# Six butterfly additions and four splits of W2 go from GpSimd to VectorE

### What does this kernel compute?

```python
x = _layernorm(x + _L0_attn_ref(x, ...))   # gated linear recurrence: a*h + u, per channel
x = _layernorm(x + _L0_ffn_ref(x, ...))    # 8 experts, top 2 by softmax router, plus shared and core paths
x = _layernorm(x + _L1_attn_ref(x, ...))   # linear attention with decay, elu(z)+1 on q and k
x = _layernorm(x + _L1_ffn_ref(x, ...))    # below

def _L1_ffn_ref(x, W1, W2, W3):
    hidden = jax.nn.silu(x @ W1.T) * (x @ W3.T)     # 1024 wide
    hidden = fwht(hidden)                           # Walsh-Hadamard, log2(1024) = 10 butterfly steps
    return hidden @ W2.T
```

### What was edited?

VectorE's program gets the two functions `butterflies` and `split_low`, word for word except for the engine, and their calls are put between its other operations. The calls leave GpSimd's program. Around them, some operations of VectorE change places: `attention_decays` goes to the start, `router_bias` ahead of the copy of x1, `combine(0, 0)` to `combine(0, 2)` ahead of `ln1_end(1)`, `routing(1, 3)` ahead of `ln2(0)`, `combine(1, 0)` ahead of `queries(0)`, and others as the diff shows. TensorE's and ScalarE's programs stay.

```diff
--- before.py
+++ after.py
@@ -1067,6 +1067,21 @@
                 ln_apply(3, h, out_tok[h][:], out_from[h], out_ready[h])
 
 
+            def butterflies(step, minus):
+
+                span = (1 << step) * D
+                src, dst = (t.rearrange("p (g two m) -> p g two m", two=2, m=span)
+                            for t in ((w2_sums[:], w[:, W2:W2_END]) if step % 2 else (w[:, W2:W2_END], w2_sums[:])))
+                if step == 0:
+                    dve.wait_ge(w2_loaded.sem, 16)
+                else:
+                    dve.wait_ge(butterfly.sem, butterfly.nth(2 * step - 1))
+                dve.tensor_tensor(dst[:, :, minus, :], src[:, :, 0, :], src[:, :, 1, :], ALU.subtract if minus else ALU.add).then_inc(butterfly.sem, 1)
+
+            def split_low(q):
+                dve.wait_ge(w2_high.sem, w2_high.nth(q))
+                dve.tensor_tensor(w2_parts[1][:, piece(q)], w2_sums[:, piece(q)], w2_parts[0][:, piece(q)], ALU.subtract).then_inc(w2_low.sem, 1)
+
             count = [0]
 
             def link(ins):
@@ -1101,6 +1116,7 @@
                 link(dve.tensor_tensor(bias_r[:, :], row[:, 2 * D:2 * D + E], cst[:, C_COST:C_COST + E], ALU.subtract))
 
 
+            attention_decays()
             decay_step(0, 0)
             decay_step(0, 1)
             square(0)
@@ -1112,47 +1128,56 @@
             decay_step(1, 0)
             decay_step(1, 1)
             ln1(0)
+            gated_x(1)
             square(1)
+            ln1_end(0)
             gate_w(1)
-            ln1_end(0)
+            router_bias()
             copy(x1_t[0], x1_turn[0], x1_copied[0])
-            gated_x(1)
-            attention_decays()
-            router_bias()
             step_input(1)
-
             routing(0, 0)
             scans(1)
+            butterflies(0, 0)
             states(1)
             for i in range(1, 5):
                 routing(0, i)
-            ln1(1)
+            butterflies(0, 1)
             routing(0, 5)
             combine(0, 0)
+            ln1(1)
+            combine(0, 1)
+            combine(0, 2)
             ln1_end(1)
-            for i in range(1, 9):
+            butterflies(1, 0)
+            combine(0, 3)
+            combine(0, 4)
+            butterflies(1, 1)
+            for i in range(5, 9):
                 combine(0, i)
             for i in range(3):
                 routing(1, i)
-
             ln2_sum(0)
+            routing(1, 3)
             ln2(0)
-            routing(1, 3)
             ln2_end(0)
             routing(1, 4)
             copy(x2_t[0], x2_turn[0], x2_copied[0])
+            butterflies(2, 0)
+            butterflies(2, 1)
             routing(1, 5)
             keys(0)
             cut(0, q_low, q_exp, q_min)
             key_sums(0)
+            combine(1, 0)
             queries(0)
-            combine(1, 0)
             combine(1, 1)
+            split_low(0)
+            inverses(0)
             values(0)
-            inverses(0)
             combine(1, 2)
             attend(0)
             combine(1, 3)
+            split_low(1)
             combine(1, 4)
             ln3(0)
             combine(1, 5)
@@ -1160,34 +1185,36 @@
             ln3_end(0)
             combine(1, 7)
             combine(1, 8)
-
             ffn_gate(0, 0)
             ln2_sum(1)
             ffn_end(0, 0)
             ln2(1)
             ffn_gate(0, 1)
+            ln2_end(1)
             ffn_end(0, 1)
-            ln2_end(1)
+            split_low(2)
             for i in range(2, 5):
                 ffn(0, i)
             keys(1)
+            key_sums(1)
             cut(1, q_low, q_exp, q_min)
-            key_sums(1)
             queries(1)
             values(1)
             inverses(1)
             ffn(0, 5)
             attend(1)
+            split_low(3)
             ffn(0, 6)
             ln3(1)
+            ffn(0, 7)
             ln3_end(1)
-            ffn(0, 7)
-            for i in range(3):
+            for i in range(5):
                 ffn(1, i)
             ln4(0)
+            ffn(1, 5)
             ln4_end(0)
-            for i in range(3, 8):
-                ffn(1, i)
+            ffn(1, 6)
+            ffn(1, 7)
             ln4(1)
             ln4_end(1)
 
@@ -1201,21 +1228,6 @@
             def x1_plus_bias(h):
                 pool.wait_ge(x1_ready[h].sem, x1_ready[h].nth())
                 pool.tensor_tensor(x1_bias[h][:], x1_tok[h][:], bias_uc[:], ALU.add).then_inc(x1_biased[h].sem, 1)
-
...
 
             def numerator(h):
                 pool.wait_ge(q_ready[h].sem, q_ready[h].nth())
@@ -1245,23 +1257,13 @@
             pool.tensor_scalar(sw2_tenth[:], w[:, SW2:SW2 + L], 0.1, None, ALU.mult).then_inc(sw2_ready.sem, 1)
             rstd(0, 0)
             output_bias()
-            butterflies(0, 0)
-            butterflies(0, 1)
             rstd(0, 1)
-            butterflies(1, 0)
             x1_plus_bias(0)
             x1_plus_bias(1)
-            butterflies(1, 1)
-            butterflies(2, 0)
             rstd(1, 0)
-            butterflies(2, 1)
-            split_low(0)
-            split_low(1)
             numerator(0)
             rstd(2, 0)
             rstd(1, 1)
-            split_low(2)
-            split_low(3)
             numerator(1)
             rstd(2, 1)
             rstd(3, 0)
```

More of the change, by code:

```diff
@@ L1203, in x1_plus_bias @@
                 pool.tensor_tensor(x1_bias[h][:], x1_tok[h][:], bias_uc[:], ALU.add).then_inc(x1_biased[h].sem, 1)
[L1205 to L1218, removed]
             def numerator(h):
```

### What does the profiler show before the change?

The page is one execution under the profiler, slowest core; times in us unless marked ns, Lnnn a source line. Parts: engine busy times, 40 slices in busy tenths (PEclk is TensorE's granted clock), DMA queues, the critical chain, the costliest instruction groups (busy, mean ns, idle before and its releaser), DMA issues.

```text
span 98.0 us, 1579 instructions; the slowest of 8 cores (93.8 to 98.0 us)
## 1 busy us (share of the span) xinstructions
PE 79.7 (81%) x544; PEld 72.1 (74%) x544; DVE 61.8 (63%) x192; ACT 45.9 (47%) x122; POOL 30.8 (31%) x35
## 2 busy tenths in 40 slices
PE   6287999796166699999389689999699999999930
PEld 2077989676056599999279568989699888999920
DVE  0841486559998921368976984828779733567441
ACT  6963998837005406679679004154331324312530
POOL 7600004025944999201902811204700220020000
PEclk9999999999975556999999999999999999999997
DMA  1799999999999800000000000000000000001001
GB/s 19 125 209 273 275 292 179 220 329 305 317 355 331 368 20 0 0 0 7 0 0 0 0 0 0 0 7 3 0 0 0 0 0 7 0 0 54 0 0 54
DMA packets 3161, 9.18 MB, mean 94 GB/s; under 512 B 457, under 2 KB 1490, under 8 KB 2642
## 3 DMA queue, kind: packets, MB, share of 16 engines
q1 hardware_dynamic: 3154, 9.09, 31.7%
HBM read 8.83 MB, written 0.26 MB: 93 GB/s over the span
## 4 chain that ended last, share of the span: by engine, by line
PE 41%; DVE 29%; DMA 12%; SPq 6%; issue 4%; ACT 4%; POOL 1%; DVEq 0%
PE bank L493 12%; DMA rows_sb<-in_rows 12%; PE bank L505 7%; PE bank L406 6%; SPq L237 4%; DVE x_tok L897 4%; PE bank L447 3%; PE bank L381 3%; DVE routing L926 2%; DVE routing L928 2%; DVE one_less_gates L952 2%; PE bank L480 2%; DVE k_state L992 2%; PE bank L337 1%; PE bank L295 1%
## 5 line engine op out<-in xcount | busy, mean ns | idle before, releaser
L713 ACT ACTIVATE expert_hidden<-bank,vectors_sb 128x128 f32<-128x128 f32 x42 | 13.1, 372 | 7.0 <-PE bank L381 6.7
L381 PE MATMUL bank<-gelu_h,weights_sb 128*128 128x128 f32 x84 | 14.2, 307 | 2.4 <-ACT expert_hidden L713 2.4
L493 PE MATMUL bank<-x_turned,weights_sb 128*128 128x128 f32 x128 | 16.0, 276 | 0.0
L493 PEld LDWEIGHTS bank<-x_turned,weights_sb 128*128 128x128 f32 x128 | 15.5, 192 | 0.4 <-ACT x_turned L653 0.2
L406 PE MATMUL bank<-weights_sb,expert_hidden 128*128 128x128 f32 x80 | 13.6, 308 | 2.1 <-DVE mixture L962 2.1
L381 PEld LDWEIGHTS bank<-gelu_h,weights_sb 128*128 128x128 f32 x84 | 12.6, 216 | 3.2 <-ACT expert_hidden L713 2.9
L406 PEld LDWEIGHTS bank<-weights_sb,expert_hidden 128*128 128x128 f32 x80 | 12.1, 219 | 2.8 <-issue 1.5
L1199 POOL TENSOR_TENSOR ln_rstd<-ln_rstd,neg_half 128x1 f32<-128x1 f32 x7 | 3.9, 561 | 26.8 <-DVE ln_rstd L893 26.8
L1214 POOL TENSOR_TENSOR w_sums<-weights_sb 128x1024 f32<-128x1024 f32 x4 | 9.6, 2400 | 2.1 <-DMA weights_sb<-in_weights 2.0
L279 PEld LDWEIGHTS bank<-x_turned,weights_sb 128*128 128x128 f32 x32 | 6.2, 292 | 4.7 <-DMA x_turned<-in_x_t 4.0
L741 ACT ACTIVATE expert_hidden<-bank 128x128 f32<-128x128 f32 x16 | 4.3, 276 | 10.9 <-PE bank L493 10.8
(11 more groups left out here) (153 smaller groups left out, 134.8 us busy)
## 6 DMA issues: line engine op xcount, KB each, us to landing
weights_sb<-in_weights SPq DMA_DIRECT2D x4, 1024.0 KB, 21.3
weights_sb<-in_weights SPq DMA_DIRECT2D x2, 768.0 KB, 13.3
weights_sb<-in_weights SPq DMA_DIRECT2D x2, 512.0 KB, 9.5
weights_sb<-in_weights SPq DMA_DIRECT2D x1, 384.0 KB, 17.6
consts_sb<-in_consts SPq DMA_DIRECT2D x1, 268.0 KB, 6.6
weights_sb<-in_weights SPq DMA_DIRECT2D x1, 264.0 KB, 10.1
rows_sb<-in_rows SPq DMA_DIRECT2D x1, 260.0 KB, 13.2
weights_sb<-in_weights SPq DMA_DIRECT2D x2, 128.0 KB, 3.9
```

Of the source, the lines that this page charges most:

```text
L381: pe.matmul(first_bank[n][:, 0:P], w[:, col:col + P], h_gelu[h][:], start=True, stop=True).then_inc(hid_z[h].sem, 1)
L493: last = pe.matmul(in_ring(h, j)[:, g * P:(g + 1) * P], w[:, col:col + P], x3_t[h][:, kt, :], start=kt == 0, stop=kt == CT - 1)
L713: act.activation(hid[h][:, t, :], first_bank[h * NT + t][:, 0:P], ACT.Gelu, bias=b).then_inc(hid_ready[h].sem, 1)
```

### How fast was the old version?

| | |
|---|---|
| measured time, median of 3 | 97.05 us (97.02 to 98.62) |
| span of the profiled execution (slowest core, core 1) | 98.0 us |
| spans of the 8 cores | 93.8 to 98.0 us |
| mean granted TensorE clock, core 1 | 0.941 |
| TensorE busy | 79.7 us (81%), 544 products |
| VectorE busy | 61.8 us (63%), 192 instructions |
| ScalarE busy | 45.9 us (47%), 122 instructions |
| GpSimd busy | 30.8 us (31%), 35 instructions |
| chain that ended last | TensorE 41%, VectorE 29%, DMA 12% |
| bytes read from HBM | 8.83 MB |

### Faster or slower?

Run time went down by 6.9%.

The changed kernel took 90.81 us (90.38 to 90.89, four runs); the kernel before 97.75 us in the runs beside it (97.02 to 98.62, four in all). The ratio is 0.931, with a 95% interval of 0.925 to 0.937: 7% faster. Ratios here, and those of the experiments, compare undisturbed executions only, and the table's row of the six spare additions takes its undisturbed cores 0 to 3 only, so a median in microseconds may lie above what its ratio says.

The account below looks back on a forecast made before the run. VectorE was taken to pace TensorE between 23 and 57 us, with TensorE busy throughout after 70 us. Sum: 97.05 - 3 - 1.4 - 1.5 + 0.3 = 91.4 us, range 89.0 to 94.4.

Parts of the forecast that it names:

- The main cause: VectorE's small operations beside GpSimd's long ones wait their turn at SBUF; the change frees about 10 us of VectorE's time.
- The work added: Ten operations moved to VectorE add 10 us there: 1.2 us for an addition of 1024 columns, 0.7 us for a split.
- The first stretch: Up to the first mixture: three VectorE stalls of about 2 us go, two additions come; 3 us won.
- the late copy: Copy of x1, now behind the router's bias, starts 3 us later, mostly hidden in a 2.26 us wait; costs 0.3 us.
- The stalled x_tok: Second layer norm's output, stalled on VectorE, makes TensorE wait 1.82 us; 1.4 us of it goes.
- The stretch behind it: Layer norm and the attention behind it: some 1.5 us more goes; stalled scans and products there counted 1.4 us.
- The other side: TensorE idles 3.6 us from 18 us, its clock stays at half longer, two additions delay the keys: 97.5 us.

### Why was the prediction right, and where it was off?

**The main cause, right.** The prediction read VectorE's long small operations as turns taken with GpSimd at SBUF, so that moving GpSimd's ten long operations to VectorE would free more of VectorE than they cost. That is the cause of the 7%: with six additions of the butterflies' size put back on GpSimd whose sums nobody uses, the changed kernel's ratio to before went from 0.931 to 1.056; a single one, right ahead of the second layer norm's `x_tok` (its output), stretched that operation from 0.41 to 2.42 us on every core and cost 3% of the kernel. The order of VectorE's operations is not the cause: with the new order alone the kernel was 2.9% slower (99.94 us), with the move alone 6% faster (ratio 0.940). The prediction put the stalls at about 10 us of VectorE's time; they were 12 to 13 us. The Trainium skill, page "SBUF — State Buffer", section "Who interferes with whom", says that VectorE and GpSimd share one port pair under an exclusive lock, held for a whole instruction. The trace agrees: two of VectorE's 128x8 operations lasted 2.31 and 2.29 us beside additions of 2.34 and 2.35 us.

**The clock, not the cause.** Core 1, the slowest before, had a granted clock of 0.50 from 30 to 36 us and was 3.2 us behind the median core (98.0 against 94.8 us). But cores 3 and 5 of the same execution had a mean granted clock of 0.992 and 0.990, as high as after (0.981 to 0.999), and still lasted 93.8 and 94.8 us, against a median of 87.5 us after.

**The work added, right.** The prediction took 1.2 us for a butterfly and 0.7 us for a split on VectorE from the row of a 128x256 addition (0.42 us). They measured 1.20 to 1.28 us and 0.68 us. They lie where VectorE had time, and TensorE hardly waits for VectorE at all: from 27 to 57 us of the slowest core after, no wait is longer than 0.43 us.

**The first stretch, too small.** The prediction expected 3 us up to the first mixture of the experts, less 0.3 us for the late copy, so 2.7 us. The median core was 4.4 us earlier at the turning of the second half's first layer norm: 1.5 us up to the core product, and 2.9 us between the two. The step that failed is "with TensorE's wait for the core weights at 27.12 us unchanged": the median start of that product moved from 27.1 to 25.6 us. The prediction's rows came from one core, where W2 landed late enough for GpSimd's first additions to meet the routing. On four of the eight cores they met the scans, and on two of these the sum of state and x as well, which TensorE needs. The timeline of VectorE in the kernel before, core 3:

```profile
20.20 2.92 DVE L882 TENSOR_TENSOR_SCAN state<-decay_a,state,step_input 128x128 f32<-128x128 f32 x2
23.15 2.38 DVE L887 TENSOR_TENSOR x_plus_state<-state,x_turned 128x256 f32<-128x256 f32 x1
```

Of TensorE on that core:

```profile
25.59 0.44 PE L331 MATMUL bank<-consts_sb,x_plus_state 128*128 128x128 f32 x2 [2.78 <-DVE x_plus_state L887]
```

There TensorE waited 2.78 us for two stalled operations, and then not at all for the weights ahead of the core product. On the other four cores it did wait 2.3 to 3.4 us ahead of that product, as the prediction said, so there the earlier start points to earlier weights. Between 30 and 36 us the DMA engines were busy 54% of the time in the profiled execution before, 40% in that after (mean of the cores), so before the loads ended some 0.8 us later (0.14 of 6 us). In the profiled executions of the six variants run beside them it was 38 to 42%, so the one of before stands out. With only the new order the loads were as early as after (39%), and the core product still started at 27.1 us, so the stalls can hold it there by themselves. How the 1.5 us divide between stalls and transfers stays open.

Nor do the 2.9 us behind the core product come from the missing stalls alone. Between that product and the turning lay 7.6 us before, 6.1 us with the new order alone, 5.7 us with the move alone and 4.7 us with both.

**The stalled x_tok, right in size, in part by luck.** The prediction saw TensorE wait 1.82 us for the stalled output of the second layer norm and took 1.4 us of it as won; the median core won 1.4 us between the turning of the first layer norm (half 1) and that of the second (half 0). But with the move alone it was 2.0 us (11.3 to 9.3 us), and the new order took 0.6 us of it back, which the prediction did not count. One reading behind it was wrong: the 0.54 us that it gives for the same `x_tok` without a stall are those of a layer norm with its source in PSUM; the one from SBUF takes 0.41 us.

**The stretch behind it, right in sum, loose in its parts.** For the layer norm and the attention the prediction expected 1.5 us; 0.6 us came up to the third layer norm of half 0, and 0.8 to 0.9 us at the second half's `x_tok`, 1.4 to 1.5 us in all. The prediction counted 1.4 us of stalled scans and products there, and nothing for that second `x_tok`. With the splits alone back on GpSimd the kernel was slower by 0.033 of the time before, 3.3 us, near half of what the whole change brought. On GpSimd they meet the keys' scans (1.80 against 0.73 us) and an `x_tok` (1.34 against 0.41 us) on every core; these two make 2.0 us of VectorE's time, and what makes up the rest is not shown.

**The late copy, right as far as it goes.** The prediction let the copy of x1 wait behind the router's bias and counted 0.3 us. TensorE did wait 2.67 us for it on the slowest core (0.7 to 2.9 us over the cores), and with the copy put ahead again the lowest run was 90.24 us against 90.38 us: that wait is mostly hidden, as on most cores the core product waits for its weights after it. A cost of some tenths is not excluded.

**The other side did not come.** The prediction's strongest way to a slower kernel was that the early idle time sets TensorE's clock to half (1.2 of 2.4 GHz) for long, and that the two additions ahead of the keys delay them in full. On core 1 after, where TensorE waited 2.88 us for the copy, the mean granted clock from 20 to 25 us was 0.66, and 1.00 from 25 us on; on core 7 it was 1.00 up to 85 us. The stretch at half clock seems to have cost nothing: core 1's core product started at 26.34 us, those of cores 3, 5 and 7, which waited 0.5 to 1.5 us for it at full clock, at 26.2 to 26.7 us. The two additions ahead of the keys ran from 42.47 to 44.82 us on core 7, beside the 24 products of TensorE that started at 42.61 us, and TensorE did not wait behind them. The prediction's sum was 91.4 us and the result 90.81 us.

### What carries over to other kernels?

Where small VectorE operations show durations close to those of a GpSimd instruction beside them, read them as waits, and ask what the kernel gains if the GpSimd work moves to VectorE: here ten operations of 10 us on VectorE came over from GpSimd, and VectorE's busy time fell by 2.9 us. An engine that looks free is no free place for streaming work if it shares its way to SBUF with the engine that paces the kernel. Look at several cores before you price a stall: on the four cores where GpSimd's first addition started at 20.3 to 21.1 us it hit the scans, on the four where it started at 22.5 to 23.2 us it hit the routing.

### What did the runs show of the hardware?

- Not every VectorE operation waits beside a GpSimd addition. The timeline of VectorE in the kernel before, core 1, around GpSimd additions that run without a gap from 23.24 to 28.11 us and again from 31.28 to 39.89 us:

```profile
25.87 0.16 DVE L927 TENSOR_REDUCE routing_scalars<-routing 128x1 f32<-128x8 f32 x1
26.07 2.07 DVE L928 TENSOR_SCALAR routing<-consts_sb,routing_scalars 128x8 f32<-128x8 f32 x1
...
33.83 0.53 DVE L897 TENSOR_SCALAR x_tok<-bank,ln_mean_var,ln_rstd 128x256 f32<-128x256 f32 x1
```

The reduction passed (0.16 us), and so did `x_tok` with its source in PSUM (0.53 us), while `x_tok` from SBUF took 2.35 us. So in this kernel the operands' place and the kind of operation decide. The section named above of the Trainium skill's page "SBUF — State Buffer" has it so: an operation of VectorE with two SBUF inputs or in a two-port mode contends, a reduction on this chip never does.

- A wait of TensorE can cost more than itself. With `x_tok` stalled by one spare addition TensorE's wait grew by 2.0 us (1.5 us on two cores). On six of the eight cores the granted clock then fell to its lower level, 1.2 GHz, for a while, and the 24 products behind it took 3.5 to 4.7 us in place of 2.94 us; on the other two, where the wait had grown by 2.0 us as well, they kept 2.94 us. The kernel before shows the same split after 1.82 to 1.83 us: four cores, core 1 among them, kept 2.94 us, and four took 4.3 to 4.6 us. TensorE before, core 0:

```profile
45.09 0.44 PE L337 MATMUL bank<-consts_sb,x_tok 128*128 128x128 f32 x2 [1.83 <-DVE x_tok L897]
...
46.11 4.27 PE L447 MATMUL bank<-x_turned,weights_sb 128*128 128x128 f32 x24
```

  So a wait of equal length was followed by the lower clock on one core and not on the next. In the kernel before that cost little: the third layer norm of half 0 followed by 14.2 us on the four cores at full clock and by 14.2 to 14.6 us on the others.
- The lock works the other way too: GpSimd's two additions for x1 plus bias took 1.57 us before and 2.39 us after, beside a butterfly of VectorE. It cost nothing: on core 7 they ended at 33.27 us, and the sum was first used at 38.61 us.
